# Queries of the second attention: pairs of heads in seven Strassen products for eight

**Trace summary.** One profiled execution on the slowest core, in us unless ns is written; L12 is line 12 of the kernel. 1 busy time (PEld: TensorE's weight loads), 2 busy tenths in 40 slices (PEclk: granted clock), 3 DMA queues, 4 the chain that ended last, 5 costly groups with the idle time before them and its releaser, 6 DMA issues.

```text
span 1720.8 us, 26939 instructions
## 1 busy us (share of the span) xinstructions
PE 1672.7 (97%) x8520; PEld 1402.3 (81%) x8520; DVE 1226.3 (71%) x2226; ACT 736.0 (43%) x1888; POOL 580.6 (34%) x443
## 2 busy tenths in 40 slices
PE   7999999999999999999999999999999999989998
PEld 5777888887888888888877787888888888868887
DVE  7779667668778778778783546666666666777775
ACT  4233222425445445445454356445454445542221
POOL 2445444444454454454452301111111111122221
PEclk9999999999999999999999999999999999999999
DMA  4455565533102102102022333233323332323231
GB/s 141 136 172 182 171 209 172 154 118 111 56 21 72 55 19 73 53 20 73 19 68 68 102 106 102 90 114 114 106 90 109 114 114 93 116 74 104 81 110 49
DMA packets 121896, 169.97 MB, mean 99 GB/s; under 512 B 9440, under 2 KB 62944, under 8 KB 121824
## 3 DMA queue, kind: packets, MB, share of 16 engines
q1 hardware_dynamic: 112480, 164.66, 29.5%
q10 hardware_dynamic: 9344, 4.40, 0.9%
HBM read 124.99 MB, written 44.04 MB: 98 GB/s over the span
## 4 chain that ended last, share of the span: by engine, by line
PE 86%; DVE 7%; issue 3%; POOL 1%; ACT 1%; DMA 1%; SPq 0%; DVEq 0%; ACTq 0%; POOLq 0%
PE bank L306 24%; PE bank L308 23%; PE bank L307 23%; PE bank L334 5%; PE bank L1977 3%; PE bank L1736 3%; PE bank L1923 3%; DVE w_o L298 1%; POOL wop L410 1%; DVE raw L1233 1%; DMA raw<-l_k_dram 1%; DVE k_raw L1322 1%; DVE q_t L1275 0%; DVE x L1376 0%; DVE st L340 0%
## 5 line engine op out<-in xcount | busy, mean ns | idle before, releaser
L306 PE MATMUL bank<-w_o,o_t 128*128 128x512 f32 x512 | 212.6, 415 | 1.4 <-DVE x L1376 1.4
L410 POOL TENSOR_TENSOR wop<-raw,wop 128x1024 fp32r<-128x1024 f32 x60 | 145.7, 2434 | 191.5 <-ACT wop L829 191.5
L308 PE MATMUL bank<-w_o,o_t 128*128 128x512 f32 x512 | 201.3, 393 | 0.0
L307 PE MATMUL bank<-w_o,o_t 128*128 128x512 f32 x512 | 199.8, 390 | 0.0
L298 POOL TENSOR_TENSOR w_q<-raw,w_q 128x512 fp32r<-128x512 f32 x32 | 41.3, 1292 | 406.3 <-ACT w_q L294 406.3
L1603 DVE TENSOR_TENSOR x<-bank,x 128x512 f32<-128x512 f32 x128 | 87.6, 690 | 65.5 <-PE bank L308 64.6
L739 POOL TENSOR_TENSOR q_sq<-q_raw 128x512 f32<-128x512 f32 x64 | 71.3, 1114 | 165.9 <-ACT q_raw L842 165.7
L829 ACT ACTIVATE wop<-raw 128x1024 fp32r<-128x1024 f32 x62 | 64.7, 1059 | 145.3 <-PE bank L308 137.7
L910 ACT ACTIVATE p_t<-bank 128x512 fp32r<-128x512 f32 x64 | 38.3, 599 | 201.3 <-PE bank L334 201.3
L306 PE MATMUL bank<-wop,cb 128*128 128x512 f32 x280 | 112.2, 401 | 12.6 <-DVE wop L1279 5.8
L1055 ACT ACTIVATE p<-sm,nmx 128x128 f32<-128x128 f32 x256 | 99.4, 393 | 51.9 <-DVE nmx L1588 51.9
(11 more groups left out here) (219 smaller groups left out, 4533.7 us busy)
## 6 DMA issues: line engine op xcount, KB each, us to landing
v_d<-stg SPq DMA_DIRECT2D x64, 256.0 KB, 2.6
k_d<-stg SPq DMA_DIRECT2D x64, 256.0 KB, 2.2
raw<-l_q_dram SPq DMA_DIRECT2D x64, 256.0 KB, 3.3
raw<-l_o_dram SPq DMA_DIRECT2D x64, 256.0 KB, 3.9
k_t<-k_d SPq DMA_DIRECT2D x32, 512.0 KB, 4.9
v<-v_d SPq DMA_DIRECT2D x32, 512.0 KB, 3.3
raw<-l_k_dram SPq DMA_DIRECT2D x19, 512.0 KB, 4.3
pk<-f_p_dram SPq DMA_DIRECT2D x33, 256.0 KB, 3.7
```

The costliest lines, as they stand in the source:

```text
L306: pe.matmul(dst, lh, rh, start=(first and k == 0), stop=False)
L307: pe.matmul(dst, lh, rl, start=False, stop=False)
L308: last = pe.matmul(dst, ll, rh, start=False, stop=(final and k == n - 1))
L410: eng.tensor_tensor(wop[:, g % RING, 1], raw_block(W_OPERAND[g % STEPS]), wop[:, g % RING, 0].bitcast(F32), ALU.subtract).then_inc(op_low, 1)
```

**Old kernel.**

| | before |
|---|---|
| time, median of 3 runs | 1724.51 us (1721.94 to 1727.41) |
| the profiled execution's own time | 1722.65 us |
| its span | 1720.8 us |
| TensorE matmul busy | 1672.7 us (97%) |
| VectorE busy | 1226.3 us (71%) |
| ScalarE busy | 736.0 us (43%) |
| GpSimd busy | 580.6 us (34%) |
| granted TensorE clock, mean | 0.994 |

**Reference program.**

```python
def _L1_xattn_ref(hidden_states, key_value_states, attention_mask, position_bias, ln_weight, w_q, w_k, w_v, w_out):
    B, LQ, LK, D, H, DH = (2, 128, 128, 512, 32, 128)
    x = _rmsnorm(hidden_states, ln_weight)
    b, lq, _ = x.shape
    lk = key_value_states.shape[1]
    h_q = (x @ w_q.T).reshape(b, lq, H, DH)
    h_k = (key_value_states @ w_k.T).reshape(b, lk, H, DH)
    h_v = (key_value_states @ w_v.T).reshape(b, lk, H, DH)
    score = jnp.einsum('bqhd,bkhd->bhqk', h_q, h_k)
    score = score + position_bias[None]
    m = attention_mask[:, None]
    score = jnp.where(m, score, -jnp.inf)
    score = jax.nn.softmax(score, axis=-1)
    score = jnp.where(m, score, 0.0)
    attn = jnp.einsum('bhqk,bkhd->bqhd', score, h_v).reshape(b, lq, H * DH)
    return hidden_states + attn @ w_out.T

x = x + _L0_xattn_ref(_layernorm(x), ctx_4096, ...)
x = x + _L0_ffn_ref(_layernorm(x), ...)
x = x + _L1_xattn_ref(_layernorm(x), ctx_4096, ...)
x = x + _L1_ffn_ref(_layernorm(x), ...)
```

**Patch.** The queries of two heads are one product of 256 outputs, 512 features and 1,024 tokens. It is cut in two along each of the three, and the eight block products become seven Strassen products, each of two 128-feature blocks with three matmuls a block (six matmuls of 512 columns). The sums of token blocks are made once, ahead of the pairs, by VectorE (sums), ScalarE (high parts) and GpSimd (low parts); the sums of weight blocks are made for each pair by GpSimd and ScalarE. ScalarE copies the first product out, and VectorE combines the rest into the queries in seven additions of 128x512 a pair. The four evictions of queries by ScalarE go. The tiles are taken in the order 0, 4, 1, 5, ... ahead of the attention so that both token halves come together, and several buffers move.

```diff
+        def q_terms(s, par):
+            x_op = (xb[:, 0], xb[:, 1], xs[:, 1], xs[:, 0], xb[:, 2], xs[:, 2], xs[:, 3])[s]
+            if s < 2:
+                w_op = wa[:, :, 2 * s * P:2 * (s + 1) * P]
+            elif s < 6:
+                w_op = ws[:, :, (1, 0, 3, 2)[s - 2], :]
+            else:
+                w_op = wl[:, par]
+            return [((w_op[:, 0, k * P:(k + 1) * P], w_op[:, 1, k * P:(k + 1) * P]), (x_op[:, 0, k, :], x_op[:, 1, k, :])) for k in range(2)]
+        Q_DONE = {(0, 0): 1, (0, 1): 4, (1, 1): 5, (1, 0): 7}
...
+            def pair_sums(i, s):
+                dve.wait_ge(q1_mm, Q_STEPS * i + s + 1)
+                acc = bank[:, s % 2, :]
+                first = isinstance(i, int) and i == 0
+                if s == 1:
...
+                    dve.tensor_tensor(q_t1[:, 0, 0:HALF], acc, q_p[:, :], ALU.add).then_inc(q1_sum, 1)
+                elif s == 2:
...
+                    dve.tensor_tensor(q_r[:, :], acc, q_p[:, :], ALU.add).then_inc(q1_sum, 1)
+                elif s == 3:
+                    dve.wait_ge(q1_sum, Q_STEPS * i + 2)
+                    dve.tensor_tensor(q_p[:, :], acc, q_r[:, :], ALU.add).then_inc(q1_sum, 1)
+                elif s == 4:
...
+                    dve.tensor_tensor(q_t1[:, 0, HALF:TOK], acc, q_p[:, :], ALU.add).then_inc(q1_sum, 1)
+                elif s == 5:
...
+                    dve.tensor_tensor(q_t1[:, 1, HALF:TOK], acc, q_p[:, :], ALU.add).then_inc(q1_sum, 1)
+                    dve.tensor_tensor(q_r[:, :], acc, q_r[:, :], ALU.add).then_inc(q1_sum, 1)
+                else:
+                    dve.wait_ge(q1_sum, Q_STEPS * i + 6)
+                    dve.tensor_tensor(q_t1[:, 1, 0:HALF], acc, q_r[:, :], ALU.add).then_inc(q1_sum, 1)
...
                         if not start:
                             for b in range(4 * j + 2 * f, 4 * j + 2 * f + 2):
                                 add_o(i - 1, b, 6 + b % 2)
+                        if f == 0 and not late:
+                            pair_sums(i + 1, 5 if j else 1)
                     if more:
                         normalised(i + j, 1 - j, 1)
                     ot1_lo(i, j, 1, par)
+                    if not late:
+                        for s in (6,) if j else (2, 3, 4):
+                            pair_sums(i + 1, s)
...
+            def queries(i, par, s):
...
+                if s == 2:
+                    pe.wait_ge(ws_low, i + 1)
+                    pe.wait_ge(q1_copy, i + 5)
+                    if first:
+                        pe.wait_ge(xs_low, 4)
+                if s >= 3:
+                    pe.wait_ge(q1_sum, Q_STEPS * i + s - 2)
+                if s == 6:
+                    wait_low(pe, c1, t1, i1)
+                product(pe, bank[:, s % 2, :], q_terms(s, par)).then_inc(q1_mm, 1)
 
             def scores(i, j, f):
                 n = 2 * i + j
-                pe.wait_ge(q1_out, 2 * n + f + 1)
+                pe.wait_ge(q1_sum, Q_STEPS * i + Q_DONE[j, f])
...
                     values(0)
-                    if not late:
-                        queries(i + 1, j, 0)
+                    for s in () if late else (5,) if j else (0, 1):
+                        queries(i + 1, 1 - par, s)
                     p_transposes(1)
                     outs(1)
...
                     values(1)
-                    if not late:
-                        queries(i + 1, j, 1)
+                    for s in () if late else (6,) if j else (2, 3, 4):
+                        queries(i + 1, 1 - par, s)
```

More of the change, by code:

```diff
@@ L173, in two_layer_block @@
[L173 to L177, removed]
+        f0b = at("f0b", [P, 2, KT, D], R + 24 * KB, F32R)
+        wctx = at("wctx", [P, 2, 2, KT, HALF], R + 40 * KB, F32R)
+        z = at("z", [P, NB, D], R + 72 * KB)
+        z_t = at("z_t", [P, 2, 2, D], R + 88 * KB, F32R)
+        qr = at("qr", [RD, TOK], R + 96 * KB)
@@ new lines, in two_layer_block @@
+        xnr = at("xnr", [P, 2, D], R + 96 * KB)
+        scr = at("scr", [P, NB, NE], R + 100 * KB)
+        rep1 = at("rep1", [P, NB, NE], R + 102 * KB)
+        rep2 = at("rep2", [P, NB, NE], R + 104 * KB)
+        w_r = at("w_r", [P, 2, D], R + 108 * KB, F32R)
+        xw2 = at("xw2", [P, 2, D], R + 108 * KB)
+        gate = at("gate", [P, NB, NE], 64 * KB)
+        lnw = at("lnw", [P, D], 66 * KB)
+        top1 = at("top1", [P, NB, 8], m + 8 * KB + 256)
+        top2 = at("top2", [P, NB, 8], m + 8 * KB + 512)
@@ L189, in two_layer_block @@
-        w_q1 = at("w_q1", [P, 2, 2, D], R + 112 * KB, F32R)
-        k_t1 = at("k_t1", [P, 2, TOK], R + 120 * KB)
+        xs = at("xs", [P, 4, 2, 2, HALF], 16 * KB, F32R)
+        xb = at("xb", [P, 3, 2, 2, HALF], R, F32R)
+        ws = at("ws", [P, 2, 4, 2 * P], R + 24 * KB, F32R)
+        wa = at("wa", [P, 2, D], R + 32 * KB, F32R)
+        wl = at("wl", [P, 2, 2, 2 * P], R + 36 * KB, F32R)
+        xd = at("xd", [P, 2, 4, 2 * P], R + 100 * KB)
+        wd = at("wd", [P, 4, 2 * P], R + 92 * KB)
@@ new lines, in two_layer_block @@
+        xc = at("xc", [P, 2, 2 * P], R + 88 * KB)
+        q_p = at("q_p", [P, HALF], R + 88 * KB)
+        q_r = at("q_r", [P, HALF], R + 90 * KB)
+        o_t1 = at("o_t1", [P, 2, 2, 2, TOK], R + 40 * KB, F32R)
+        q_t1 = at("q_t1", [P, 2, TOK], R + 72 * KB)
+        k_t1 = at("k_t1", [P, 2, TOK], R + 80 * KB)
+        m1 = at("m1", [P, NB, P], R + 96 * KB)
+        p1 = at("p1", [P, 2, 4, P], R + 100 * KB)
+        p_t1 = at("p_t1", [P, 2, D], R + 104 * KB)
+        w_o1 = at("w_o1", [P, 2, 2, 2, D], R + 112 * KB, F32R)
@@ L337, in two_layer_block, with ln_stats @@
         LN_BANKS = ((4, 5), (6, 7), (2, 3), (4, 5))
-        def ln_stats(dve, i, b):
-            dve.bn_stats(st[:, b, :], x[:, b, :]).then_inc(ln_stats_out, 1)
+        def ln_stats(dve, i, b, tile=None):
+            dve.bn_stats(st[:, b, :], x[:, b if tile is None else tile, :]).then_inc(ln_stats_out, 1)
             dve.wait_ge(ln_stats_out, tiles_of(i, b + 1))
@@ L360, in ln_apply, with ln_transpose @@
             act.activation(xn[:, b % 2, :], x[:, b, :], ACT.Identity, bias=nmr[:, b:b + 1], scale=rs[:, b:b + 1]).then_inc(ln_xn, 1)
[L362 to L366, removed]
+        def ln_transpose(pe, i, b):
+            pe.wait_ge(ln_xn, applied(i, b + 1))
             if b >= 2:
                 pe.wait_ge(ln_done, tiles_of(i, b - 1))
-            transposes(pe, LN_BANKS[i][b % 2], (xn if src is None else src)[:, b % 2, :]).then_inc(ln_tr, 1)
+            transposes(pe, LN_BANKS[i][b % 2], xn[:, b % 2, :]).then_inc(ln_tr, 1)
         def ln_high(act, i, b):
@@ L498, in f0_free, with q_weights @@
             if i == F0_V:
-                eng.wait_ge(z_mm, NB)
-            if i == F0_Q:
                 eng.wait_ge(fill_mm, NB)
-            if i == F0_Q + 2:
-                eng.wait_ge(q1_mm, 2)
         F0_EARLY = {3: (F0_R, F0_A), 4: (F0_A + 1, F0_A + 2), 5: (F0_A + 3,), 6: (F0_X, F0_X + 1), 7: (F0_X + 2, F0_X + 3)}
-        F0_LATE = range(F0_W, F0_Q + 2)
+        F0_LATE = range(F0_W, F0_Q)
         def wctx_tile(b):
-            return [(wctx[:, 0, kt, b * P:(b + 1) * P], wctx[:, 1, kt, b * P:(b + 1) * P]) for kt in range(KT)]
+            own = slice((b % 4) * P, (b % 4 + 1) * P)
+            return [(wctx[:, b // 4, 0, kt, own], wctx[:, b // 4, 1, kt, own]) for kt in range(KT)]
         def l1_items(i, j):
[L515 to L530, removed]
+            if isinstance(i, int) and i >= H // 2 - 2:
+                return [(l1e_c, 0, 2 * (i - (H // 2 - 2)) + j, "o")]
+            return [(l1_c, i, 1, "q0"), (l1_c, i, 2, "q1"), (l1_c, i, 3, "o")] if j else [(l1_c, i, 0, "o")]
+        def q_weights(i):
+            if isinstance(i, int) and i < 2:
+                return [(f0_c, 0, F0_Q + 2 * i + j) for j in range(2)]
+            return [(l1_c, i - 2, 1 + j) for j in range(2)]
         def o_weight(i, j):
             if isinstance(i, int) and i >= H // 2 - 2:
-                return l1e_c, 0, 1 + 2 * (i - (H // 2 - 2)) + j
-            return l1_c, i, 2 * j + 1
+                return l1e_c, 0, 2 * (i - (H // 2 - 2)) + j
+            return l1_c, i, 3 * j
         def groups(eng, body):
@@ L666, in _ @@
                 load(sp, f0_c, 0, i, f0_src(i))
-            sp.wait_ge(ln_tr, tiles_of(2, NB))
+            for k in range(4):
+                sp.wait_ge(fill_stored[k], 16 * (FILLS // 4))
             for h in range(2):
@@ L675, in pair @@
                     for chunks, t, k, what in l1_items(i, j):
-                        src = row(l1_q, n + 3) if what == "q" else row(l1_o, n)
+                        src = row(l1_o, n) if what == "o" else row(l1_q, 2 * i + (4 if what == "q0" else 5))
                         load(sp, chunks, t, k, src)
@@ L780, in _, with q_diffs @@
                 pool.tensor_tensor(rs2[:, 4 * f:4 * f + 4], ve2[:, 4 * f:4 * f + 4], minus_half[:, 0:4], ALU.pow).then_inc(ln2_rs, 1)
-            low(pool, f0_c, 0, F0_Q + 2, f0_dst(F0_Q + 2, 1), f0_dst(F0_Q + 2, 0))
+            def q_diffs(i):
```

(228 more changed lines are left out.)

153 lines of the change are left out of this document (73 added, 80 removed).

**Effect.** Run time went up by 7.3%.

| | before | after |
|---|---|---|
| time, median | 1725.95 us (4 runs, the earlier three and one more beside the change) | 1851.49 us (1849.33 to 1855.83, 4 runs) |
| ratio, with its 95% interval | | 1.0735 (1.0706 to 1.0763) |
| span of the profiled execution | 1720.8 us | 1847.5 us |
| first scores of the second attention start at | 1021.2 us | 1029.2 us |
| from there to the start of the last output product added to x | 509.0 us | 627.7 us |

The change makes the kernel 126 us slower. Of the 126.7 us between the two spans, 118.7 lie in the pairs of heads, 8.0 ahead of them and none behind. With the sums that follow products 1 and 5 (a pair's seven products are counted from 0) moved to another place in VectorE's order, and nothing else changed, the kernel takes 1742.55 us.

A forecast was written before the change was run, and what follows sets the result against it. TensorE set the pace before; now it would wait for VectorE's sums: 6.7 us lost less 1.4 saved a pair, 79 us over 15 pairs, plus 3 us at the stage's start, gives 1806 us, range 1780 to 1829.

The forecast's parts named there:

- the forecast reason: Second attention's pairs: early sums after products 1 and 5 hold back VectorE's softmax, then TensorE waits; slower 0.93.
- the loss of a pair: Pairs of heads: 6.7 us lost to waits, 1.4 us saved, so 5.3 us a pair, 79 us over 15 pairs.
- the product saved: Query products: one of eight removed, six matmuls of 512 columns, saving 1.4 us a pair, 21 us over 15 pairs.
- The waits themselves: TensorE waiting for VectorE's series within a pair: 4.4 us lost in the second half, 2.3 us in the first.
- The length of the series: VectorE from the end of product 5: twelve full operations, five small ones and about 0.4 us of handovers, 10.0 us.
- GpSimd has room: GpSimd was taken to have room for its work under the change; no cost was given for it.
- The start of the stage: Ahead of the first product, where new operands are made: an estimated 3 us added.
- The other side: VectorE's spare third absorbs the sums without delaying TensorE, nearly all 21 us stay: 1705 us; faster had chance 0.04.

**Why the prediction was wrong.**

**Slower, and for the forecast reason.** A pair's seven products are counted from 0. The prediction was that VectorE would stand waiting for products 1 and 5, whose sums come early in its order, with the softmax of the second token half behind them, and that TensorE would then wait for the series of VectorE's work that follows. That is the main cause of the 126 us: with only these sums moved behind that softmax and the first normalisation, the same work took 1742.55 us for 1851.49. That gain holds what hung on the early place besides the waits: the lower clock, and an operation of VectorE's that GpSimd had stretched. Leaving out nearly all the work of the sums but keeping their places and waits took 1790.94 us (one run). It is where the sums wait, more than what they cost.

**The step that failed is the loss of a pair, 5.3 us, 79 us in all: TensorE's clock was left out.** The sum had 6.7 us of waits less 1.4 us for the product saved, and nothing for the clock. Nine pairs of the changed kernel between 1110.90 and 1462.15 us take 39.0 us each, against 30.85 before: 8.2 us lost. Of the ten pairs that start there, nine open with TensorE's clock at a lower level, after a wait of about 3 us for the sum of product 6. In the window from 1305.08 to 1310.90 the granted clock was 0.71 in the mean, part of it at 1.2 GHz and the rest at 2.4, and work that takes 4.08 us in the other half of the pair took 5.82. Over the ten pairs this stretch took 6.1 us in the mean, from 4.20 us, in the one at a granted clock of 1.00, to 7.08: 1.9 us a pair, by estimate 29 us in 15 pairs, of the 45 us between the forecast of 1806 us and the measured time. With the two early sums moved, the waits ahead of a pair were about 1 us, the clock of the pairs was 1.00, and the pair took 31.51 us. The Trainium skill (TensorE: Matmul & The Clock Gate, Part 1) describes a clock of two levels that follows how busy the engine has lately been; the trace agrees that it falls with the waits, in nine openings of ten, from a granted 1.00 before to 0.94 in the pairs.

The trace of the kernel before had such a case, at the start of the stage: after a wait of 2.75 us eight matmuls of scores took 2.08 us for 1.05, at a granted clock of 0.50.

```profile
1035.64 2.08 PE L1923 MATMUL bank<-k_t,q_t 128*128 128x128 f32 x8 [2.75 <-ACT q_t L1047]
```

**The waits themselves were nearly right.** From the end of product 5 to the next scores 10.0 us were forecast, against 5.6 us of TensorE's work; the trace has 10.0 (1333.69 to 1343.68) and 5.6. From the end of product 1 to product 4, 9.3 us against 7.0 were forecast; the trace has 9.5 (1315.42 to 1324.94) and 6.9. That is 7.0 us lost in this pair for the 6.7 forecast. The product saved gives about 1.2 us and not 1.4: the other seven take 10.1 us in this pair, for 11.3 before. 7.0 and 1.9 less 1.2 make 7.7 of the 8.2 us; the rest is not traced.

**The length of the series was right by luck.** Two errors cancel in the 10.0 us. Many VectorE operations follow one another at 0.60 us and not at the 0.73 us that was taken. And the last normalisation of P (p times inv, its reciprocal row sums), at the end of the series, takes 1.79 us and not 0.69, because GpSimd makes the low part of a weight beside it. "GpSimd has room" was true of its busy time (10.4 us of 38.6) and wrong of its effect on VectorE: with most of GpSimd's work in the pairs left out the kernel took 1802.46 us (one run), 49.0 less.

**The start of the stage was too cheap.** 3 us were forecast for making the new operands ahead of the first product; the first scores start 8.0 us later than before (1029.2 for 1021.2). Ahead of them TensorE waits 3.7 us for VectorE, until 1010.09, and from 1010.00 to 1016.90 its granted clock is 0.62, by estimate 2.6 us more (0.38 of 6.9).

**The other side.** The case for 1705 us was that VectorE's spare third takes the sums without delaying TensorE. With the sums in a better place VectorE did take them (26.83 us busy in a pair of 31.51), but the gain was still not there: the pair is 0.7 us longer than before. The saving goes to the handover from product 6 to its sum to the next scores, about 1 us a pair (16.2 us of waits), and to a wait for GpSimd's low part of the output weights (7.3 us in all, 0.5 a pair); the rest is not traced. No order of these sums that was run beat the kernel before.

**What to carry to other kernels.**

When work is added to an engine that runs in order, ask of each new wait what stands behind it: an instruction that waits for a late producer holds back work whose inputs are long there, and a busy share of two thirds tells nothing of it. A result that another engine needs at once, ahead of its very next instruction, costs a full handover each time, here about 1 us a pair, which ate most of the saved product. Waits of TensorE are to be priced with the matmuls behind them, since those may run at the lower clock.

**What the runs showed of the hardware.**

Two effects had not been expected at their size. VectorE's normalisation of P (p times inv), with both operands in SBUF, took 1.79 us for 0.69 beside a GpSimd operation, and the GpSimd operation behind that, on 256 columns, 1.17 us (0.72 in one case with the early sums moved, where the two did not meet); with GpSimd's operations cut to a few columns p times inv had a mean of 0.71. And after a wait of 3.0 us the opening scores took 2.07 us for eight matmuls that take 1.05 us elsewhere, so that a wait of TensorE cost up to 2.9 us more in the stretch behind it (7.01 us from 1343.68 to 1350.69, for 4.08). It did not do so every time: after a wait of 3.11 us at 1149.55 the granted clock stayed at 1.00, and the stretch took 4.20 us.
